# Score rows and routed rows turned on VectorE and by transfers instead of TensorE

**Profile.** One profiled execution on the slowest core, in us unless ns is written; L12 is line 12 of the kernel. 1 busy time (PEld: TensorE's weight loads), 2 busy tenths in 40 slices (PEclk: granted clock), 3 DMA queues, 4 the chain that ended last, 5 costly groups with the idle time before them and its releaser, 6 DMA issues.

```text
span 2445.7 us, 30936 instructions
## 1 busy us (share of the span) xinstructions
PE 2385.4 (98%) x10756; PEld 1958.7 (80%) x10756; DVE 1479.9 (61%) x2670; ACT 945.3 (39%) x1531; POOL 517.1 (21%) x573
## 2 busy tenths in 40 slices
PE   7899999999999999999999999999999999999997
PEld 6578888888888887788888888888788888888885
DVE  5779999889999888576666666666431121122121
ACT  4444444444444444333433433433432222222221
POOL 1122112212112211244344344343110110011011
PEclk9999999999999999999999999999999999999999
DMA  5811111111111113422222222222220110111011
GB/s 201 276 29 57 62 51 42 42 42 54 63 51 42 42 43 108 167 87 87 103 86 86 103 86 86 103 86 93 102 53 1 34 34 19 15 34 31 3 18 18
DMA packets 86042, 167.53 MB, mean 69 GB/s; under 512 B 11713, under 2 KB 12201, under 8 KB 85983
## 3 DMA queue, kind: packets, MB, share of 16 engines
q1 hardware_dynamic: 76254, 141.53, 17.0%
q0 software_dynamic: 9728, 25.24, 4.5%
HBM read 97.17 MB, written 66.27 MB: 67 GB/s over the span
## 4 chain that ended last, share of the span: by engine, by line
PE 86%; DVE 3%; ACT 3%; issue 2%; DMA 0%; POOL 0%; ACTq 0%; SPq 0%; POOLq 0%; DVEq 0%
PE ffn_acc L821 41%; PE ffn_up L223 39%; PE ffn_side L223 4%; PE ffn_side L829 2%; DVE a_ta L1149 1%; DVE a_tb L1145 1%; ACT a_zs L1028 1%; ACT tokens L1021 1%; DVE ffn_xTl L870 1%; ACT ffn_xTh L851 0%; ACT ffn_up L839 0%; PE ffn_side L1399 0%; DMA a_zn<-zlo 0%; ACT ffn_hidh L845 0%; ACT spectra L194 0%
## 5 line engine op out<-in xcount | busy, mean ns | idle before, releaser
L821 PE MATMUL ffn_acc<-weights,ffn_hidh 128*128 128x512 f32 x2560 | 877.8, 392 | 1.0 <-DVE weights L200 1.0
L856 DVE TENSOR_TENSOR ffn_hidl<-ffn_up,ffn_hidh 128x512 fp32r<-128x512 f32 x384 | 263.3, 686 | 714.4 <-ACT ffn_hidh L845 714.3
L821 PEld LDWEIGHTS ffn_acc<-weights,ffn_hidh 128*128 128x128 f32 x2560 | 480.8, 188 | 99.3 <-DVE weights L200 1.4
L223 PE MATMUL ffn_up<-ffn_xTh,spectra 128*128 128x512 f32 x1536 | 518.4, 392 | 7.6 <-DVE ffn_hidl L856 4.7
L223 PE MATMUL ffn_up<-ffn_xTh,weights 128*128 128x512 f32 x1536 | 517.6, 391 | 0.0
L845 ACT ACTIVATE ffn_hidh<-ffn_up 128x512 fp32r<-128x512 f32 x384 | 229.7, 598 | 620.5 <-PE ffn_acc L821 617.9
L223 PE MATMUL ffn_up<-ffn_xTl,spectra 128*128 128x512 f32 x1024 | 399.7, 390 | 0.0
L821 PE MATMUL ffn_acc<-weights,ffn_hidl 128*128 128x512 f32 x1024 | 398.8, 389 | 0.0
L223 PEld LDWEIGHTS ffn_up<-ffn_xTh,spectra 128*128 128x128 f32 x1536 | 288.4, 189 | 68.0 <-DVE ffn_hidl L856 5.1
L223 PEld LDWEIGHTS ffn_up<-ffn_xTh,weights 128*128 128x128 f32 x1536 | 289.9, 189 | 61.8
L1149 DVE TENSOR_TENSOR a_ta<-a_ta,a_tb 128x512 f32<-128x512 f32 x288 | 229.1, 796 | 2.2
(11 more groups left out here) (152 smaller groups left out, 2636.6 us busy)
## 6 DMA issues: line engine op xcount, KB each, us to landing
y_mid<-tokens SPq DMA_DIRECT2D x32, 512.0 KB, 3.0
tokens<-y_mid SPq DMA_DIRECT2D x16, 1024.0 KB, 7.6
b_x<-in_x SPq DMA_DIRECT2D x16, 1024.0 KB, 5.5
out<-rk_u SPq DMA_DIRECT2D x16, 1024.0 KB, 4.2
tokens<-in_x SPq DMA_DIRECT2D x30, 512.0 KB, 7.1
tokens<-rows_by_rank SPq DMA_DIRECT2D x16, 512.0 KB, 4.3
weights_raw<-in_W SPq DMA_DIRECT2D x4, 1024.0 KB, 13.8
weights_raw<-in_W SPq DMA_DIRECT2D x8, 512.0 KB, 6.6
```

Of the source, the lines that this page charges most:

```text
L223: op = pe.matmul(out, a, b, start=(n == 0), stop=(last and n == len(pairs) - 1))
L821: last = pe.matmul(self.acc[t][:, :], a, b, start=(f == 0 and n == 0), stop=(f == self.nf - 1 and n == 2), skip_group_check=True)
L856: self.nc.vector.tensor_tensor(self.hid[1][:, f % 2, :], self.up[f % 2][:, :], self.hid[0][:, f % 2, :].bitcast(F32), ALU.subtract)\
```

**Timings so far.**

- median of 3 runs: 2446.22 us (2444.56 to 2446.91)
- profiled execution: 2447.48 us, span 2445.7 us
- PE busy: 2385.4 us (98%)
- DVE busy: 1479.9 us (61%)
- ACT busy: 945.3 us (39%)
- POOL busy: 517.1 us (21%)
- granted clock: 0.992
- DMA: 167.53 MB, 86042 packets, mean 69 GB/s

**Computes.**

```python
x = x + xattn(ctx_1024, layernorm(x), ...)
#   dcwhz = filtered context by FFTs; xr = ffn(x, g1, be1, W1a, b1a, W1b, b1b)
#   y = xr * dcwhz
#   y = silu(layernorm(y, g2, be2) @ W2a + b2a) @ W2b + b2b + y        # 512 -> 1024 -> 512
x = x + ffn_topk(layernorm(x), w_router, W1, b1, W2, b2)
#   scores = h @ w_router; the best 256 of each 512 tokens are selected
#   processed = gelu(selected @ W1 + b1) @ W2 + b2                     # 512 -> 2048 -> 512
#   output = h with sigmoid(score) * processed added at the selected rows
```

**Change tried.** In the 14 middle bodies of stage B and the 6 middle bodies of stage C the next unit's rows take another way. They are loaded with a row order that interleaves the tiles (`Turned.load`; in B by a second load of the same rows), normalised whole by ScalarE in B, turned in blocks of 32x32 by VectorE, and 16 transfers move the blocks to their partitions. The split then goes by feature block from SBUF, not by row tile from PSUM. The first and last bodies keep the transposes on TensorE. The statistics in B are computed at hidden tile 4 for two units ahead; the indexed stores of the ranked rows wait for the input split. The last unit makes its last two down products tile by tile, the load of the routed weights is issued in the last body of B, and the opening block that loaded the identity and set constants is merged into the set-up.

```diff
             m_wp1.load(sp)
             m_pet.load(sp)
+            sp.dma_start(ident, T["ident"]).then_inc(s_id, 16)
             sp.dma_start(bp1[:, :], T["bp1"]).then_inc(s_in, 16)
...
         @block.vector
         def _(dve):
+            for k, v in enumerate(CONSTANTS):
+                nc.vector.memset(const[:, k, :], v).then_inc(s_const, 1)
...
                 last.then_inc(self.s_sum, 1)
         last.then_inc(self.s_down, 1)
 
+    def down_last_two(self, pe, u):
+
+        pe.wait_ge(self.s_hid, self.tiles(u) + self.nf + 2)
+        for t in range(NT):
+            cut = slice(t * P, (t + 1) * P)
+            for f in (self.nf - 2, self.nf - 1):
+                s = f % 2
+                terms = passes(self.hid[0][:, s, cut], self.hid[1][:, s, cut], self.w2[0][:, f, :], self.w2[1][:, f, :])
+                for n, (a, b) in enumerate(terms):
+                    last = pe.matmul(self.acc[t][:, :], a, b, start=False, stop=(f == self.nf - 1 and n == 2),
+                                     skip_group_check=True)
+            if t < NT - 1:
+                last.then_inc(self.s_sum, 1)
+            else:
+                last.then_inc(self.s_down, 2)
+
     def transpose(self, pe, src, ident, t):
...
+
+
+class Turned:
+
+
+
+
+    def __init__(self, nc, sem, name, ffn, src, blocks, moved):
+        self.nc, self.ffn, self.src, self.blocks, self.moved = nc, ffn, src, blocks, moved
+        self.s_loaded = sem(f"{name}_rows_loaded")
+        self.s_blocks = sem(f"{name}_blocks_turned")
+        self.s_moved = sem(f"{name}_blocks_moved")
+
+    def load(self, sp, rows):
+
+        for i in range(NT):
+            at = slice(32 * i, 32 * i + 32)
+            sp.dma_start(self.src[at, :, :], rows(i)).then_inc(self.s_loaded, 16)
+
+    def blocks_turn(self, dve, tile, t):
+        src = tile.rearrange("p (b d) -> p b d", d=32)
+        out = self.blocks.rearrange("p (b t n) -> p b t n", t=NT, n=32)[:, :, t, :]
+        self.nc.vector.transpose(out, src).then_inc(self.s_blocks, 1)
+
+    def move(self, sp):
+
+        blocks = self.blocks.rearrange("p (k j n) -> p k j n", k=KC, j=4)
+        for i in range(NT):
+            for j in range(4):
+                sp.dma_start(self.moved[32 * j:32 * j + 32, :, i * P:(i + 1) * P],
+                             blocks[32 * i:32 * i + 32, :, j, :]).then_inc(self.s_moved, 16)
+
+    def input_hi(self, act, k):
+        self.nc.scalar.activation(self.ffn.xT[0][:, k, :], self.moved[:, k, :], ACT.Copy).then_inc(self.ffn.s_thi, 1)
+
+    def input_lo(self, dve, u, k):
+        dve.wait_ge(self.ffn.s_thi, self.ffn.rows(u) + k + 1)
+        self.nc.vector.tensor_tensor(self.ffn.xT[1][:, k, :], self.moved[:, k, :], self.ffn.xT[0][:, k, :].bitcast(F32),
+                                     ALU.subtract).then_inc(self.ffn.s_xT, 1)
...
             sp.dma_start(X[:, :, :], one(T["x"], b)).then_inc(s_x, 16)
             if first:
                 sp.wait_ge(ffn.s_down, ffn.tiles(0) + 2)
-                next_w1.load(sp)
+                load_rows(sp, b + 2)
             elif not last:
                 sp.wait_ge(s_r, NT * b)
                 sp.dma_start(Y[1 - par][:, :, :], one(y_dram, b + 1)).then_inc(s_yl[1 - par], 16)
+                if not isinstance(b, int) or b < NB - 2:
+                    sp.wait_ge(s_scaled, NT * b)
+                    load_rows(sp, b + 2)
+                sp.wait_ge(td.s_blocks, NT * b)
+                td.move(sp)
             else:
                 sp.wait_ge(s_r, NT * b)
                 sp.wait_ge(rk.s_sct, 16 * NT * 2)
                 load_routed(sp, xs_dram, sel, 0, s_sel)
+                sp.wait_ge(ffn.s_xT, ffn.rows(b) + NT)
+                next_w1.load(sp)
             if not first:
...
         batches_loop(sp, body)
 
     def gpsimd(pool):
-        def add_bias(n, par):
+        def add_bias(n, i, par, early):
             for t in range(NT):
-                pool.wait_ge(s_hat, ffn.rows(n) + t + 1)
+                if early:
+                    pool.wait_ge(s_hat, ffn.rows(n) + t + 1)
+                elif t == 0:
+                    pool.wait_ge(s_yl[par], 16 * i + 16)
                 nc.gpsimd.tensor_tensor(Y[par][:, t, :], Y[par][:, t, :], b2, ALU.add).then_inc(s_yb, 1)
 
         pool.wait_ge(s_vec, 16)
-        add_bias(0, 0)
+        add_bias(0, 0, 0, True)
 
         def body(b, i, par, first, last):
             if not first:
                 rk.ln.pool(pool, b - 1, shift=True)
-            if not last:
-                ln0.pool(pool, b + 1, shift=True)
+            if first:
+                ln0.pool(pool, 1, shift=True)
+            else:
+                rk.post(pool, b - 1, isinstance(b, int) and b == 1)
+            if first:
+                add_bias(1, 0, 1, True)
+                pool.wait_ge(s_hat, ffn.rows(1) + NT)
+                ln0.pool(pool, 2, shift=True)
+            elif not last:
+                if not isinstance(b, int) or b < NB - 2:
+                    pool.wait_ge(s_scaled, NT * b)
+                    ln0.pool(pool, b + 2, shift=True)
+                add_bias(b + 1, i + par, 1 - par, False)
+                pool.wait_ge(ffn.s_xT, ffn.rows(b + 1) + NT)
             if not first:
-                rk.post(pool, b - 1, isinstance(b, int) and b == 1)
                 rk.scatter(pool, b - 1, xs_dram)
-            if not last:
-                add_bias(b + 1, 1 - par)
 
...
                 act.wait_ge(s_yl[par], 16)
             if t >= 2:
-                act.wait_ge(ffn.s_t, ffn.rows(n) + t - 1)
+                act.wait_ge(ffn.s_t, ffn.turned(n) + t - 1)
             nc.scalar.activation(hat[:, t % 2, :], Y[par][:, t, :], ACT.Identity, bias=ln0.shift[:, t:t + 1],
                                  scale=ln0.rstd[:, t:t + 1]).then_inc(s_hat, 1)
 
+        def scale(n, t):
+            if t == 0:
+                act.wait_ge(ln0.s_shift, n + 1)
+                if not isinstance(n, int) or n > 2:
+                    act.wait_ge(td.s_blocks, NT * (n - 2))
+            nc.scalar.activation(hats[:, t, :], Yt[:, t, :], ACT.Identity, bias=ln0.shift[:, t:t + 1],
+                                 scale=ln0.rstd[:, t:t + 1]).then_inc(s_scaled, 1)
+
         def body(b, i, par, first, last):
+            beside = not first and not last
             for f in range(NF):
...
                     m_w2.split_hi(act, f)
                 if f == 2 and not first:
                     rk.normalise(act, b - 1, isinstance(b, int) and b == 1)
-                if f in ((6, 7) if first else (5, 6)) and not last:
-                    hat_tile(b + 1, 1 - par, f - (6 if first else 5))
-            ffn.input_hi(act, b + 1, 0)
-            ffn.input_hi(act, b + 1, 1)
+                if first and f in (6, 7):
+                    hat_tile(1, 1, f - 6)
+                if beside and f in (0, 1):
+                    scale(b + 1, 2 * f)
+                    scale(b + 1, 2 * f + 1)
+            if beside:
+                act.wait_ge(ffn.s_up, ffn.tiles(b) + NF)
+                act.wait_ge(td.s_moved, 16 * 4 * NT * b)
+                for k in range(KC):
+                    td.input_hi(act, k)
+                return
+            turned = ffn if first else next_ffn
+            u = 1 if first else 0
+            turned.input_hi(act, u, 0)
+            turned.input_hi(act, u, 1)
             if last:
                 next_w1.split_hi(act, 0)
             else:
-                hat_tile(b + 1, 1 - par, 2)
-                hat_tile(b + 1, 1 - par, 3)
-            ffn.input_hi(act, b + 1, 2)
-            ffn.input_hi(act, b + 1, 3)
+                hat_tile(1, 1, 2)
+                hat_tile(1, 1, 3)
+            turned.input_hi(act, u, 2)
+            turned.input_hi(act, u, 3)
 
...
                 nc.vector.tensor_tensor(rk.x1[:, t, :], rk.x1[:, t, :], X[:, t, :], ALU.add).then_inc(rk.s_x1, 1)
 
         def body(b, i, par, first, last):
+            beside = not first and not last
             for f in range(NF):
                 ffn.hidden_lo(dve, b, f)
+                if beside and f in (1, 2):
+                    for t in (2 * f - 2, 2 * f - 1):
+                        dve.wait_ge(s_scaled, NT * (b - 1) + t + 1)
+                        if not (isinstance(b, int) and b == 1):
+                            dve.wait_ge(td.s_moved, 16 * 4 * NT * (b - 1))
+                        td.blocks_turn(dve, hats[:, t, :], t)
                 if first:
                     if f == 0:
...
                         rk.count(dve, b - 1, 2 * f - 9, ffn.side[0][:, :])
                     if f == 6:
                         rk.ranks(dve, b - 1)
-                if not last and f == (4 if first else 2):
-                    dve.wait_ge(s_yl[1 - par], 16 * (i + par) + 16)
-                    ln0.dve(dve, Y[1 - par], b + 1)
+                if first and f == 4:
+                    dve.wait_ge(s_yl[1], 16)
+                    ln0.dve(dve, Y[1], 1)
+                if f == (7 if first else 4) and (not isinstance(b, int) or b < NB - 2):
```

(139 more changed lines are left out.)

**Estimate beforehand.** The prediction took TensorE to bound the kernel where the change acts. From 2446 us it subtracted 35 us for transposes, 2 for the start and 1 for the last unit, giving 2408 us, range 2399 to 2422.

**After the run.** The kernel now needs 1.5% less time.

| | before | after |
|---|---|---|
| median | 2446.2 us (2444.56 to 2446.91) | 2407.72 us (2407.53 to 2408.23, 4 runs) |
| span of the profiled execution | 2445.7 us | 2406.0 us |
| PE busy, instructions | 2385.4 us, 10756 | 2348.0 us, 10436 |
| DVE busy | 1479.9 us | 1510.3 us |
| DMA | 167.53 MB, 86042 packets | 203.25 MB, 140380 packets |

The ratio of the times is 0.9847 (95% interval 0.9835 to 0.9858), 38.5 us less. TensorE has 320 instructions fewer, which is 16 in each of 20 units.

The account below looks back on a forecast made before the run.

Parts of the forecast that it names:

- The new limit: End of a unit: the input split waits for ScalarE's last hidden tile; the last of four subtractions ends near 1660.8 us.
- the slack: End of a unit: about 1.5 us expected between the last split subtraction and TensorE's need for it, with no stall.
- The strongest way to end slower: Moves, 512 byte pieces or VectorE's queue arrive late, so each of 20 units waits 4 us before its first product: 2488 us.
- The start: Kernel's opening: without the initial block and its barrier, the first weight load goes out some 2 us earlier.
- The end: Last unit: tiles finished one after the other, so VectorE's outputs no longer queue behind the last product; about 1 us.
- the main term: Middle units of stages B and C: TensorE loses two 0.87 us transpose pieces in each of 20 units, 35 us.

**Why the prediction was right.**

**The main cause is TensorE's own time.** The forecast took TensorE as the limit in every unit, since the chain of waits never left it, and counted 20 units that lose 16 transposes. Two pieces of 0.87 us gave 35 us. The period fell from 45.81 to 44.01 us, 1.80 us, 36 us in all. With the changed kernel kept and 16 unused transposes given back to TensorE in each of the 20 units, the time returned from 2407.7 to 2443.8 us. So in these units the turning on VectorE and the transfers, the statistics moved to the fifth tile and the second load of the rows cost nothing; the gain is the time of the instructions that left TensorE. The small miss of 0.06 us per unit is mostly the product behind a transpose piece, which takes 2.74 us, not 2.72.

The Trainium skill, in VectorE: DVE Perf Modes, section Rules for kernel authors, advises TensorE for a 128x128 transpose wherever PSUM can take the result. Here the measurement decides otherwise: with TensorE 98% busy, each set of 16 such transposes costs 1.80 us of the end, and the block turns and moves cost none of it.

**The new limit was sized rightly.** The next unit's input can be split only behind ScalarE's last hidden tile of the unit. The forecast put the last of four subtractions 1.5 us ahead of the moment when TensorE needs it. In the changed kernel's trace that subtraction ends at 1545.56 and the next unit's first product starts at 1547.17, 1.61 us. With each subtraction done twice, 2.4 us more, TensorE waited 0.92 us in each of the 20 units: the slack is there and it is that small. The strongest way to end slower, 16 transfers so late that each unit waits 4 us, did not come: they land some 11 us before they are read.

**The start** was put at some 2 us. The first product came 2.1 us earlier, and with this merge alone the kernel before took 2444.25 instead of 2446.38 us, ratio 0.9992 [0.9983, 1.0001]. The interval includes no gain at all; the term itself is seen in the traces, where TensorE's first wait is 7.6 to 7.9 us with the merge and 9.8 to 9.9 without. With the old start put back into the changed kernel the time was 5.3 us longer, which the term does not explain in full. Its profiled execution ran longer at half clock, but one of its runs took 2412.45 us at the changed kernel's mean clock of 0.993, so the rest stays open.

**The end** was put at 1 us, for VectorE's outputs that no longer queue behind the last product. The size is about the net, but the mechanism was wrong: VectorE's queue did not set the end. GpSimd's four indexed stores of the output tiles do. They follow each other every 1.86 us and start 1.5 us behind the first output's start. The first output and the last store, before and then after:

```profile
2427.46 2.73 DVE L1752 SCALAR_TENSOR_TENSOR rk_x<-ffn_acc,c_wtb,rk_x 128x512 f32<-128x512 f32 x4 [2.47 <-PE ffn_acc L821]
2434.58 1.55 POOL L1678 DMA_INDIRECT out<-rk_x,c_tokb  x1 [0.30 <-issue]
```

```profile
2387.90 0.75 DVE L1915 SCALAR_TENSOR_TENSOR rk_x<-ffn_acc,c_wtb,rk_x 128x512 f32<-128x512 f32 x1 [1.81 <-PE ffn_acc L850]
2395.02 1.55 POOL L1825 DMA_INDIRECT out<-rk_x,c_tokb  x1 [0.30 <-issue]
```

In the kernel before, VectorE's last output was done at 2430.19, 4.4 us before its store began. What the new order moves is the first output: it starts 3.6 us ahead of the last product's start instead of 1.2, and so the stretch behind that start fell from 17.1 to 14.5 us. In exchange `down_last_two` waits 1.5 us for both hidden tiles before its first product, and its first 24 products take 5.75 us where two pieces of twelve take 5.44. From the start of the hidden tile's down product ahead of them (2420.68, then 2381.78) to the end of the span, 25.0 us became 24.2. With the old order put back the kernel took 2408.2 us, 0.5 us more, less than its runs spread.

**What the forecast left out** went both ways. Two losses are seen in the traces and were not tested by a run. In the first body of stage B the statistics for two units ahead, 2.9 us on VectorE, now stand right ahead of the input split. TensorE's next transposes wait for the subtractions behind them, and the next unit comes 0.75 us later (the first two rows are VectorE's, the third is TensorE's):

```profile
1011.32 2.47 DVE L95 BATCH_NORM_STATS2 bln_stats<-weights_raw 128x6 f32<-128x512 f32 x4
1014.24 1.25 DVE L900 TENSOR_TENSOR ffn_xTl<-ffn_side,ffn_xTh 128x512 fp32r<-128x512 f32 x2
1014.96 1.25 PE L859 MATMUL ffn_side<-ident,hat 128*128 128x128 f32 x8 [0.27 <-DVE ffn_xTl L900]
```

In body 14 of stage B nothing holds GpSimd's bias addition back, and it runs beside the scores. These are the operations of DVE and POOL there, in the changed kernel:

```profile
1611.26 1.19 DVE L1414 TENSOR_SCALAR spectra_raw<-spectra_raw,rk_scores 128x128 f32<-128x128 f32 x1
1612.38 1.79 DVE L1411 CUSTOM_DVE_ANT_0 spectra_raw<-rk_rec,spectra_raw 128x512 f32<-128x512 f32 x1
```

```profile
1610.62 5.94 POOL L1541 TENSOR_TENSOR tokens<-tokens,spectra_raw 128x512 f32<-128x512 f32 x4
```

A score that took 0.68 us in the unit before took 1.79 us, and the operation behind it 1.19 instead of 0.29. TensorE waited 0.7 us for its score transposes and lost 0.9 us there in all. In the middle units the same addition stands beside operations of VectorE that read PSUM, and these keep their 0.74 and 0.75 us. The Trainium skill, in GPSIMD Engine Reference, section 1, Specifications, says that GpSimd and VectorE share SBUF interfaces and contend when VectorE's instruction has two inputs in SBUF or runs in a 2-port performance mode. By that rule the score, with both inputs in SBUF, would slow, and the trace agrees. The operation behind it reads one tensor; in which mode it ran no run here shows.

One gain came that was not forecast: 2.3 us between the first product and the transposes in the first unit of stage A. In the kernel before a stretch of the set-up ran at half the clock, that is 1.2 instead of 2.4 GHz, and at the same place of the changed kernel it did not (windows: start and end us, length, PE, PEld, DVE, ACT and POOL busy with instructions, granted clock, DMA share, GB/s). First before, then after:

```profile
85.30:88.70 3.40, 3.40 (x10) 2.26 (x9) 1.10 (x2) 1.60 (x3) 0.00 (x0) 0.50 0.74 191
```

```profile
83.20:86.60 3.40, 3.40 (x15) 1.78 (x14) 0.39 (x1) 1.61 (x3) 0.00 (x0) 1.00 0.87 261
```

TensorE started 10 matmuls in those 3.4 us instead of 15, behind a wait of 1.9 us that both kernels have. Half the speed for 3.4 us is 1.7 us; another wait of TensorE in the set-up, 0.9 us before and 0.3 after, makes up most of the rest. The gain does not come with the change each time. With only the indexed stores put back, and with only the merge made in the kernel before, the set-up again took as long as before (161.2 and 162.4 us, against 161.8 before and 159.5 after); with only the old order of the last products put back it took 159.3. One trace of each kernel cannot say whether the change makes the short form more frequent. So the forecast of 2408 us met 2407.7 us partly because terms of one to two microseconds that it did not have went both ways: the sum is right to 1 us by luck, the main term and the slack by mechanism, and the term for the end only in its size.

**What to carry to other kernels.**

When one engine fills the chain of waits, an instruction taken from it is worth its pitch there, times its count, as long as the replacement ends before the limit engine asks for it; compare the replacement's last end with the next first product and write down the slack. Here 1.6 us of slack per unit carried a gain of 36 us, and 2.4 us more work on an engine that is only 63% busy cost some 24 us of it. When a reordering at the end shortens one queue, look for the wait that it makes at its own start, and ask first which queue ends last: here it was GpSimd's stores, not VectorE's outputs.

**What the runs showed of the hardware that was not expected.**

- A wait of TensorE costs more than its length: behind a wait of 0.92 us the next 36 matmuls took 8.45 us instead of 8.16, so 0.29 us more, in each of 20 units. Behind the wait of 1.5 us in the last unit 24 products took 5.75 us instead of 5.44.
- The same set-up ran with and without one stretch of 3.4 us at half clock (1.2 GHz) in the executions of different kernels, which moves the end by 1.7 us; differences of 2 us in 2400 can't be given to a change from one trace.
- A VectorE operation with two inputs in SBUF took 1.79 instead of 0.68 us beside a GpSimd addition, while beside GpSimd's indexed stores four subtractions with two inputs in SBUF took 2.49 us, as without them; one of the four stores took 1.50 us instead of 0.96.
